# First pairs of a fused vision-text layer: weights awaited one by one, router weights centred ahead of the first projection, lower parts split by two engines, idle products on TensorE

## The chip, the cores and the metric

The kernel runs on one NeuronCore of a Trainium2 chip. The metric is the device time of one execution in microseconds (us), the median over several runs. Beside the runs there is one profiled execution, with a record of every instruction, of which a trace is read below.

The engines are named as in the profile: PE is TensorE (matrix products; PEld are its weight loads), DVE is VectorE, ACT is ScalarE, POOL is GpSimd, SP is SyncE, which only issues transfers here. They run side by side and wait for one another by semaphores; each works through its own list of instructions in order.

## The reference

For 128 images: cut into 143 patches and project them, put a class token in front, add a position term, append 32 text tokens (176 rows of 128 numbers per image), then one attention layer and one layer of eight experts, each on a normalised copy and added to its input.

```python
patches = x.reshape(B, C, PW, P1, PH, P2).transpose(0, 2, 4, 3, 5, 1).reshape(B, PW*PH, 768)
h = concat([cls, patches @ W.T + b], 1) + pos_emb
h = concat([h, txt], 1)                                   # (128, 176, 128)
xn = layernorm(h)
embs = relu(xn @ We1 + be1) @ We2 + be2
kq = relu(xn @ Wk1 + bk1) @ Wk2 + bk2;  K, Q = halves of kq
h = h + softmax(Q @ K.T) @ embs
y = layernorm(h).reshape(N, 128)                          # N = 22528
probs = softmax(y @ Wr, axis=0)
vals, idx = top_k(probs.T, 1024)                          # for each of 8 experts
out_e = gelu(y[idx] @ W1 + b1) @ W2 + b2
h = h + scatter_add(idx, vals * out_e)
```

## The kernel before, in words

The 128 images are taken as 64 pairs. Everything up to the router logits is done pair by pair; after the last pair come the search for each expert's 1024 rows and then the experts.

Some products need nearly full precision. Their operands are split into a rounded upper part (type fp32r, `..._hi`) and the difference as a lower part (`..._lo`); three products stand for one (lower weights by upper data, upper by upper, upper by lower; `product`, L387 to L389). So each x is rounded by ACT (`round_x`, L854) and its lower part is formed by POOL (`split_x`, L1469), in two halves of 858 numbers per partition. The weights of the patches, of the up projection (`wup`) and of the keys (`wkq`) are split once, by DVE (L1063 to L1073).

A pair runs through these stages, on different engines: `project` (18 products on PE, two halves of 9), `keep_hT` (ACT, L862, out of the accumulator), `turn_h` (PE, L548: rows back to tokens, by a matrix `turn_w` that holds the identity and, in 8 more columns, the centred router weights), `stats_h0` and `mean_variance` (DVE, L1121 and L1131), `rstd` (POOL, L1479 and L1481), `normalise_h0` (DVE, L1148: `xn`), `keep_h0` (DVE, L1157), `turn_xn` (PE, L559), `keep_xnT` (ACT, L926) and `split_xnT` (DVE, L1091), `up` (PE, 12 products), `relus` (ACT, L871 and L876), `split_hid0` (POOL) and `split_hid1` (DVE, L1086), `keys` (PE, 6 products), `embed` (PE, L588), then the attention, the residual and the second normalisation.

The stages of several pairs are interleaved by a function `step(t)` on each engine, for t = -3 up to 64: step t treats pair t in the attention, pair t+1 in `up`, pair t+2 in `turn_h`, pair t+3 in `project`. What does not exist yet (`there`) is left out, so the first three steps are the same list with gaps. The steps -3 to 1 are written out, then comes a loop, then six more steps. There is no planner; the order on each engine is the order in which the code is written.

Before the first step: SP issues the patch weights, x of pairs 0 and 1, and six weights; ACT issues eight small ones. These fourteen share one semaphore, `weights_loaded`, and whoever needs any of them waits for all (`16 * NW`, NW = 14). DVE sets constants, splits the patch weights, waits for all fourteen, splits `wup` and `wkq`, and then centres the router weights, which PE has summed in `centre_router` (L531); PE reaches that in `turn_h(0)`, after the whole projection of pair 0. POOL forms all lower parts of x. A buffer `xs` holds two pairs of x as they come; the parts `xs_hi`, `xs_lo` have room for one.

Of the kernel before, what the change touches and what calls it, by code (L numbers as in the profile page):

```python
# [22 lines left out]
D = 128  # L23
# [7 lines left out]
XD = D + 8  # L31
# [3 lines left out]
E = 8  # L35
# [23 lines left out]
def fusion_program(nc, x, txt, tok_w, tok_b, cls, pos, w_up, b_up, w_e2, w_e2t, b_e2, b_e2t, w_kq, b_kq,  # L59
# [17 lines left out]
    with ctx:  # L77
# [3 lines left out]
        def sem(name):  # L81
            return ctx.enter_context(nc.semaphore(name))
# [152 lines left out]

        s_w = sem("weights_loaded")
# [118 lines left out]
        NW = 14  # L355
# [54 lines left out]
        def _(sp):  # L410
# [103 lines left out]
        def _(pe):  # L514
            pe.wait_ge(s_wl, 1)
# [11 lines left out]
            def centre_router():  # L527

                pe.wait_ge(s_w, 16 * NW)
                pe.wait_ge(s_const, 1)  # L530
                pe.matmul(B[5][:, 0:E], ones_s[:], wr_s[:], start=True, stop=True).then_inc(s_cs, 1)  # L531
                pe.wait_ge(s_wc, 1)
                for m in range(2):
                    pe.matmul(B[7][:, m * E:(m + 1) * E], we2t_s[:, m, :], turn_w[:, D:XD], start=True, stop=True)
                pe.matmul(B[7][:, 2 * E:3 * E], be2t_s[:], turn_w[:, D:XD], start=True, stop=True
                          ).then_inc(s_ew, 1)

            def turn_h(t, par):

                pe.wait_ge(s_hT, t + 1)  # L540
                if isinstance(t, int) and t == 0:
                    centre_router()
                    pe.wait_ge(s_wl, 2)
                    pe.wait_ge(s_ht0, 1)
                turn_chunk(par, 0)
# [17 lines left out]
            def up(t):  # L563

                pe.wait_ge(s_xnl, t + 1)
                for m in range(4):
# [5 lines left out]
            def keys(t):  # L572

                for m in range(2):
# [59 lines left out]

            def step(t, par):
                if there(t):
                    keys(t)
                    embed(t)
# [209 lines left out]
        def _(act):  # L848
# [67 lines left out]
            def set_class_columns():  # L916
                act.wait_ge(s_w, 16 * NW)
# [9 lines left out]

            def step(t, par):
                if there(t + 2):
                    keep_hT(t + 2, par)  # L930
# [18 lines left out]
                if isinstance(t, int) and t == -3:  # L949
                    set_class_columns()  # L950
# [3 lines left out]
            for dst, src in ((tokb_s[:], tok_b), (cls_s[:], cls), (wr_s[:], wr), (turn_w[:, 0:D], ident),  # L954
                             (be2t_s[:], b_e2t), (ident_s[:], ident), (bup_s[:], b_up), (bkq_s[:], b_kq)):
                act.dma_start(dst, src).then_inc(s_w, 16)
            round_x(0, 0, 0)
# [90 lines left out]
        def _(dve):  # L1048
# [17 lines left out]
            dve.wait_ge(s_w, 16 * NW)  # L1066
            split = ((wup_s, wup_hi, wup_lo), (wkq_s, wkq_hi, wkq_lo))
            for w, w_hi, w_lo in split:
                last = dve.tensor_copy(w_hi[:], w[:])
            last.then_inc(s_wh, 1)  # L1070
            dve.wait_ge(s_wh, 2)
            for w, w_hi, w_lo in split:
                last = dve.tensor_tensor(w_lo[:], w[:], w_hi[:].bitcast(f32), ALU.subtract)  # L1073
            last.then_inc(s_wl, 1)
# [4 lines left out]
            dve.wait_ge(s_ew, 1)  # L1079
            dve.tensor_copy(we2_s[:, :, D:XD], B[7][:, 0:2 * E].rearrange("p (m e) -> p m e", m=2))  # L1080
            dve.tensor_copy(be2_s[:, D:XD], B[7][:, 2 * E:3 * E]).then_inc(s_ex, 1)
            dve.wait_ge(s_ex, 1)
# [105 lines left out]

            def step(t, par):
                if there(t):  # L1190
# [272 lines left out]
        def _(pool):  # L1463
            pool.wait_ge(s_const, 1)

            def split_x(t, par, half):
                pool.wait_ge(s_xh, 2 * t + 1 + half)
                part = slice(3 * half, 3 * half + 3)
# [28 lines left out]

            def step(t, par):
                if there(t + 3):
                    split_x(t + 3, 1 - par, 0)  # L1500
# [131 lines left out]
```

## Time and profile before

| | us |
|---|---|
| median of 3 runs | 1030.53 (1030.16 to 1034.3) |
| the profiled execution's own time | 1033.59 |
| its span, first to last instruction | 1031.8 |
| PE busy in the span | 903.2 |
| ACT, POOL, DVE busy | 717.8, 655.5, 647.2 |

Times in the rows below count from the start of the span. Matrix products overlap, so what one costs is read from the distance of two starts. A row of the chain of waits gives start, length and instruction of a piece of the chain that ended last; a row of the timeline gives start, length, engine, line, operation, what is written and read, how often, and in square brackets how long the engine had stood idle and for whom.

### The profile page before, as it was taken

To read this page: it belongs to the slowest core of one execution; us is meant where nothing else is said; L and a number is where in the kernel's file an instruction comes from. 1 tells how busy PE (TensorE), PEld (TensorE's weight loads), DVE (VectorE), ACT (ScalarE), POOL (GpSimd) and SP (SyncE) were. 2 spreads that over 40 slices of the span, in tenths; PEclk is the share of its full clock that TensorE was granted. 3 is DMA by queue.
4 is the path that set the end of the run, shared out by engine and by line. 5 is a ranking of instruction groups with operands and counts; after the bars stand their busy time and mean duration, and the time that the engine had idled before them with its cause. 6 is when DMAs were issued, how large, how long until landed. Compare 5 with 4: busy or idle time off the path is not lost.

```text
span 1031.8 us, 25016 instructions
## 1 busy us (share of the span) xinstructions
PE 903.2 (88%) x6744; PEld 854.8 (83%) x6744; DVE 647.2 (63%) x2326; ACT 717.8 (70%) x1705; POOL 655.5 (64%) x772
## 2 busy tenths in 40 slices
PE   4899999999999999999999999998544579997842
PEld 4799999999999999999999999998533357775641
DVE  3677777777777777777777777777456833311100
ACT  2588888888888888888888888886446234553211
POOL 3576776766766767767667667674100277878885
PEclk8999999999999999999999999999755569998966
DMA  6234344344343443443443444437220013333332
GB/s 199 79 105 134 109 116 123 106 120 121 106 130 111 111 129 109 117 122 107 118 122 106 129 112 109 131 103 234 64 37 0 16 51 39 42 41 44 37 38 23
DMA packets 108509, 99.33 MB, mean 96 GB/s; under 512 B 35263, under 2 KB 90047, under 8 KB 108223
## 3 DMA queue, kind: packets, MB, share of 16 engines
q1 hardware_dynamic: 96063, 90.36, 31.4%
q0 software_dynamic: 11264, 8.40, 6.1%
q10 hardware_dynamic: 1152, 0.20, 0.1%
q8 instruction: 15, 0.25, 0.1%
q14 instruction: 15, 0.12, 0.0%
HBM read 70.92 MB, written 27.98 MB: 96 GB/s over the span
## 4 chain that ended last, share of the span: by engine, by line
PE 75%; POOL 9%; DVE 7%; issue 5%; DMA 1%; ACT 1%; SPq 1%; DVEq 0%; ACTq 0%; POOLq 0%
PE bank L387 11%; PE bank L388 11%; PE bank L389 11%; PE bank L588 8%; POOL out L1539 7%; PE bank L548 4%; PE bank L631 4%; PE bank L598 4%; PE bank L623 3%; PE bank L809 3%; PE bank L627 3%; PE bank L821 2%; PE bank L559 2%; PE bank L601 2%; DVE reach L1264 1%
## 5 line engine op out<-in xcount | busy, mean ns | idle before, releaser
L1469 POOL TENSOR_TENSOR parts<-xs,parts 128x858 fp32r<-128x858 f32 x128 | 258.1, 2017 | 13.3 <-ACT parts L854 13.3
L871 ACT ACTIVATE shared<-bank,bup_s 128x352 f32<-128x352 f32 x256 | 134.6, 551 | 35.2 <-PE bank L389 35.2
L387 PE MATMUL bank<-parts 128*128 128x286 f32 x384 | 123.4, 321 | 12.0 <-POOL parts L1469 12.0
L1481 POOL TENSOR_TENSOR rs<-rs,half_s 128x3 f32<-128x3 f32 x128 | 119.1, 930 | 10.0
L854 ACT CAST parts<-xs 128x858 fp32r<-128x858 f32 x128 | 115.7, 904 | 12.9 <-PE bank L389 11.1
L1529 POOL DMA_INDIRECT xs<-xm_dram,row x64 | 62.9, 983 | 92.6 <-DVE row L1406 73.4
L1474 POOL TENSOR_TENSOR parts<-shared,parts 128x352 fp32r<-128x352 f32 x64 | 60.9, 951 | 94.4 <-ACT parts L876 94.4
L1539 POOL DMA_INDIRECT out<-lg_y,row x64 | 101.1, 1579 | 24.2 <-issue 18.3
L389 PE MATMUL bank<-parts 128*128 128x286 f32 x384 | 115.5, 301 | 0.0
L388 PE MATMUL bank<-parts 128*128 128x286 f32 x384 | 115.2, 300 | 0.0
L1479 POOL TENSOR_TENSOR rs<-mv,eps_s 128x3 f32<-128x3 f32 x128 | 25.1, 196 | 128.3 <-DVE mv L1131 128.3
L892 ACT ACTIVATE xm<-h,shift,rs 128x128 f32<-128x128 f32 x192 | 94.7, 494 | 16.8 <-POOL shift L1488 16.7
L588 PE MATMUL bank<-we_s,shared 128*128 128x136 f32 x768 | 99.3, 279 | 0.0
L588 PEld LDWEIGHTS bank<-we_s,shared 128*128 128x128 f32 x768 | 96.5, 190 | 0.0
L387 PE MATMUL bank<-xnT_hi,wup_lo 128*128 128x352 f32 x256 | 89.4, 349 | 1.3 <-DVE xnT_lo L1091 1.3
L387 PEld LDWEIGHTS bank<-parts 128*128 128x128 f32 x384 | 74.6, 194 | 12.2 <-issue 10.3
L882 ACT ACTIVATE kT<-bank,bkq_s 64x176 f32<-64x176 f32 (+1 forms) x192 | 66.9, 380 | 24.5 <-PE bank L389 23.7
L388 PE MATMUL bank<-xnT_hi,wup_hi 128*128 128x352 f32 x256 | 83.2, 325 | 0.0
L389 PE MATMUL bank<-xnT_lo,wup_hi 128*128 128x352 f32 x256 | 82.8, 323 | 0.0
L905 ACT ACTIVATE shared<-bank,nmax 128x176 f32<-128x176 f32 x192 | 76.0, 404 | 8.2 <-DVE nmax L1113 7.1
L1439 DVE TENSOR_TENSOR lg_y<-bank,b_s 128x512 f32<-128x512 f32 x16 | 11.1, 691 | 107.6 <-PE bank L821 77.4
L388 PEld LDWEIGHTS bank<-parts 128*128 128x128 f32 x384 | 74.5, 194 | 0.0
(209 smaller groups left out, 2534.9 us busy)
## 6 DMA issues: line engine op xcount, KB each, us to landing
xs<-in_x SPq DMA_DIRECT2D x128, 429.0 KB, 3.3
w_s<-in_w SPq DMA_DIRECT2D x2, 2048.0 KB
out<-h SPq DMA_DIRECT2D x64, 56.0 KB
xm_dram<-xm SPq DMA_DIRECT2D x64, 56.0 KB
out<-h SPq DMA_DIRECT2D x64, 55.5 KB
xm_dram<-xm SPq DMA_DIRECT2D x64, 55.5 KB
shared<-in_txt SPq DMA_DIRECT2D x64, 32.0 KB, 2.9
out<-h SPq DMA_DIRECT2D x64, 32.0 KB
```

The source lines that it names most:

```text
L387: pe.matmul(to, w_lo, x_hi, start=start, stop=False)
L388: pe.matmul(to, w_hi, x_hi, start=False, stop=False)
L389: return pe.matmul(to, w_hi, x_lo, start=False, stop=stop)
L588: last = pe.matmul(B[7][:, c * XD:(c + 1) * XD], chunk(hid[:, 2 + m, :], c), we2_s[:, m, :], start=(m == 0), stop=(m == 1))
L854: act.copy(xs_hi[:, part, :], xs[:, par, part, :]).then_inc(s_xh, 1)
L871: act.activation(hid[:, m, 0:2 * TOK], UP[m][:, 0:2 * TOK], ACT.Relu, bias=bup_s[:, m:m + 1]).then_inc(s_ra, 1)
L882: last = act.activation(kT[m * DA:(m + 1) * DA, to:to + n], B[2][0:DA, first:first + n], ACT.Identity, bias=bkq_s[0:DA, :])
L892: last = act.activation(xm[:, par, c, :], h1[:, par, c, 0:D], ACT.Identity, bias=shift[:, 1, c:c + 1], scale=rs2[:, 1, c:c + 1])
L905: act.activation(prob[:, c, :], scored, ACT.Exp, bias=nmax[:, c:c + 1], accum_out=rsum[:, c:c + 1]).then_inc(s_exp, 1)
L1469: pool.tensor_tensor(xs_lo[:, part, :], xs[:, par, part, :], xs_hi[:, part, :].bitcast(f32), ALU.subtract).then_inc(s_xl, 1)
L1481: pool.tensor_tensor(rs[:, 1, :], rs[:, 0, :], half_s[:, 0:3], ALU.pow).then_inc(s_r[1], 1)
L1539: pool.indirect_dma_start(out=rows_dram, in_=y[:, n % 4, c, :], in_offset=None, out_offset=bass.IndirectOffsetOnAxis(ap=row[:, e, 4 * q + ...
```

## The change

Nothing of the arithmetic changes. The order of the first three steps (t = -3, -2, -1) is written out by hand in a function `fill` on PE, ACT, DVE and POOL; from step 0 on the lists are as before.

- **Weights.** `weights_loaded` is split: `router_weights_loaded` (wr and the identity in `turn_w`), `class_token_loaded`, `up_weights_loaded`, and the other nine. SP issues `wup` ahead of x of pair 1. ACT issues four small loads at the start and the four others behind its first two roundings. The waits for the nine stand now in `router_of_embeddings` on PE, ahead of `keep_h0(0)` on DVE and ahead of `keep_xnT(0)` on ACT.
- **Router.** PE sums the router weights ahead of the first projection, and DVE centres them between its two halves of x of pair 0. The small products with We2 and be2 stay (`router_of_embeddings`), and are kept by DVE at the end of step -1.
- **Lower parts.** Of the first three pairs DVE forms four of the six halves: (0,0), (0,1), (1,1), (2,1); POOL (1,0) and (2,0).
- **Idle products.** PE starts with 30 products of a block of ones with itself, 128x128 in f32, as soon as DVE has set its constants; nothing reads their result.

```diff
--- before.py
+++ after.py
-        NW = 14
+        NW = 9
+        WARM = 30
...
             load_txt(0, 0)
+            sp.dma_start(wup_s[:], w_up).then_inc(s_wu, 16)
             load_x(1, 1)
-            for dst, src in ((wup_s[:], w_up), (we2t_s[:], w_e2t), (pos_s[:], pos), (wkq_s[:], w_kq),
+            for dst, src in ((pos_s[:], pos), (wkq_s[:], w_kq), (we2t_s[:], w_e2t),
                              (we2_s[:, :, 0:D], w_e2), (be2_s[:, 0:D], b_e2)):
...
         def _(pe):
+            pe.wait_ge(s_const, 1)
+            for n in range(WARM):
+                pe.matmul(B[2][:, 0:128], ones_s[:], ones_s[:], start=True, stop=True)
+            pe.wait_ge(s_wr, 32)
+            pe.matmul(B[5][:, 0:E], ones_s[:], wr_s[:], start=True, stop=True).then_inc(s_cs, 1)
             pe.wait_ge(s_wl, 1)
...
+            def fill(t, par):
+                if t == -1:
+                    turn_xn(0)
+                if t >= -2:
+                    turn_h(t + 2, par)
+                    turn_h_on(par)
+                project(t + 3, 1 - par, 0)
+                if t == -1:
+                    up(0)
+                project(t + 3, 1 - par, 1)
+                if t == -2:
+                    router_of_embeddings()
...
         @block.scalar
         def _(act):
...
+            def fill(t, par):
+                if t == -3:
+                    round_x(0, 0, 0)
+                    load((ident_s[:], ident), (be2t_s[:], b_e2t), loaded=s_w)
+                    round_x(0, 0, 1)
+                    load((bup_s[:], b_up), (bkq_s[:], b_kq), loaded=s_w)
+                    set_class_columns()
+                    round_x(1, 1, 0)
+                if t == -2:
+                    keep_hT(0, 0)
+                    round_x(1, 1, 1)
+                    round_x(2, 0, 0)
+                if t == -1:
+                    keep_hT(1, 1)
+                    act.wait_ge(s_w, 16 * NW)
+                    keep_xnT(0)
+                    round_x(2, 0, 1)
+                    relus(0)
+                    round_x(3, 1, 0)
...
+            load((wr_s[:], wr), (turn_w[:, 0:D], ident), loaded=s_wr)
+            load((tokb_s[:], tok_b), (cls_s[:], cls), loaded=s_cl)
...
         @block.vector
         def _(dve):
...
+            def split_x(t, par, half):
+                dve.wait_ge(s_xh, 2 * t + 1 + half)
+                wait(dve, s_xl, 2 * t + half)
...
+            split_x(0, 0, 0)
             dve.wait_ge(s_cs, 1)
             dve.scalar_tensor_tensor(out=turn_w[:, D:XD], in0=B[5][:, 0:E], scalar=-1.0 / D, in1=wr_s[:],
                                      op0=ALU.mult, op1=ALU.add).then_inc(s_wc, 1)
+            split_x(0, 0, 1)
+            dve.wait_ge(s_wu, 16)
+            split_weights(2, wup_s, wup_hi, wup_lo)
...
+            def fill(t, par):
+                if t == -2:
+                    stats_h0(0, 0)
+                    mean_variance(0, st1, mv1, s_st1, None, s_mv1)
+                    split_x(1, 1, 1)
+                    for c in range(3):
+                        normalise_h0(0, 0, c)
+                    dve.wait_ge(s_w, 16 * NW)
+                    keep_h0(0, 0)
+                    split_weights(3, wkq_s, wkq_hi, wkq_lo)
+                if t == -1:
+                    stats_h0(1, 1)
+                    mean_variance(1, st1, mv1, s_st1, None, s_mv1)
+                    split_xnT(0)
+                    split_x(2, 0, 1)
+                    normalise_h0(1, 1, 0)
+                    split_hid1(0)
+                    normalise_h0(1, 1, 1)
+                    normalise_h0(1, 1, 2)
+                    keep_h0(1, 1)
+                    keep_router_of_embeddings()
...
         @block.gpsimd
         def _(pool):
...
             def split_x(t, par, half):
                 pool.wait_ge(s_xh, 2 * t + 1 + half)
+                if isinstance(t, int) and t <= 3:
+                    pool.wait_ge(s_xl, 2 * t + half)
...
+            def fill(t, par):
+                if t >= -2:
+                    split_x(t + 3, 1 - par, 0)
+                    pool.wait_ge(s_mv1, t + 3)
+                    wait(pool, s_xn, t + 2)
+                    rstd(t + 2, mv1, rs1, s_r1)
+                if t == -1:
+                    split_hid0(0)
```

How the lists move, in rows of instructions (line numbers are each kernel's own; names in brackets are the semaphores an instruction waits for). PE at the end of the projection of pair 0, before; `bank` is an accumulator, `parts` the split x and weights, `shared` the projected x:

```order
L389 MATMUL bank<-parts 128x286
L531 MATMUL bank<-wr_s,ones_s 128x8 [waits constants_made,weights_loaded,hT_ready]
L534 MATMUL bank<-turn_w,we2t_s 128x8 [waits router_weights_centred]
L534 MATMUL bank<-turn_w,we2t_s 128x8
L535 MATMUL bank<-turn_w,be2t_s 128x8
L548 MATMUL bank<-turn_w,shared 128x136 [waits class_column_set,weights_split]
```

PE at its very start, in the change:

```order
L518 UNCONDITIONAL_BRANCH [waits barrier_Pool_Activation_PE_DVE_SP_release]
L522 MATMUL bank<-ones_s 128x128 [waits constants_made]
L522 MATMUL bank<-ones_s 128x128 x29
L524 MATMUL bank<-wr_s,ones_s 128x8 [waits router_weights_loaded]
L391 MATMUL bank<-parts 128x286 [waits x_halves_split,weights_split]
L392 MATMUL bank<-parts 128x286
```

The sum of the router weights stands now ahead of the first projection and behind the 30 idle products, and the products with We2 no longer stand ahead of the first `turn_h`.

DVE between its constants and the statistics of pair 0, before:

```order
L1063 CAST parts<-tokw_s 128x768 [waits patch_weights_loaded]
L1065 TENSOR_TENSOR parts<-tokw_s,parts 128x768 [waits weights_rounded]
L1069 CAST wup_hi<-wup_s 128x512 [waits weights_loaded]
L1069 CAST wkq_hi<-wkq_s 128x256
L1073 TENSOR_TENSOR wup_lo<-wup_s,wup_hi 128x512 [waits weights_rounded]
L1073 TENSOR_TENSOR wkq_lo<-wkq_s,wkq_hi 128x256
L1077 SCALAR_TENSOR_TENSOR turn_w<-bank,wr_s 128x8 [waits router_weights_summed]
L1080 COPY we_s<-bank 128x2x8 [waits router_of_embeddings_done]
L1081 COPY be_s<-bank 128x8
L1121 BN_STATS st<-bank 128x6 [waits h_turned,router_of_embeddings_kept]
```

The same place in the change:

```order
L1114 CAST parts<-tokw_s 128x768 [waits patch_weights_loaded]
L1116 TENSOR_TENSOR parts<-tokw_s,parts 128x768 [waits weights_rounded]
L1127 TENSOR_TENSOR parts<-xs,parts 128x858 [waits x_halves_rounded]
L1132 SCALAR_TENSOR_TENSOR turn_w<-bank,wr_s 128x8 [waits router_weights_summed]
L1127 TENSOR_TENSOR parts<-xs,parts 128x858 [waits x_halves_split,x_halves_rounded]
L1118 CAST wup_hi<-wup_s 128x512 [waits up_weights_loaded]
L1120 TENSOR_TENSOR wup_lo<-wup_s,wup_hi 128x512 [waits weights_rounded]
L1181 BN_STATS st<-bank 128x6 [waits h_turned]
```

Two halves of x have come in, the split of `wkq` and the router copies have gone from here, and the centring waits for PE's sum with the second half queued behind it.

DVE behind the statistics of pair 0, in the change:

```order
L1127 TENSOR_TENSOR parts<-xs,parts 128x858 [waits x_halves_split,x_halves_rounded]
L1208 TENSOR_SCALAR xn<-bank,mv,rs 128x128 [waits rstd1_ready]
L1208 TENSOR_SCALAR xn<-bank,mv,rs 128x128 x2
L1217 TENSOR_TENSOR shared<-bank,pos_s 128x408 [waits h_turned,weights_loaded]
L1118 CAST wkq_hi<-wkq_s 128x256
L1120 TENSOR_TENSOR wkq_lo<-wkq_s,wkq_hi 128x256 [waits weights_rounded]
```

The first of these rows is new here and so are the last two; the wait for the nine weights sits on the fourth.

## Rows read from the trace of the kernel before

**Rows 1.** The page: its first line.
```profile
span 1031.8 us, 25016 instructions
```

**Rows 2.** Stretches, core 0: us, PE, PEld, DVE, ACT, POOL busy, clock, DMA, GB/s.
```profile
0.00:10.00 10.00, 0.00 (x0) 0.00 (x0) 3.27 (x14) 3.10 (x3) 1.96 (x5) 1.00 0.76 236
...
40.00:50.00 10.00, 10.00 (x80) 9.99 (x79) 7.62 (x28) 7.46 (x20) 4.33 (x6) 1.00 0.35 102
...
200.00:700.00 500.00, 500.00 (x3797) 499.49 (x3797) 383.48 (x1324) 435.82 (x1100) 352.16 (x459) 1.00 0.42 116
```

**Rows 3.** Stretches again, where the granted clock moves.
```profile
18.00:19.00 1.00, 0.00 (x0) 0.00 (x0) 1.00 (x2) 0.00 (x0) 0.40 (x1) 0.95 0.50 199
...
25.50:26.00 0.50, 0.50 (x5) 0.50 (x4) 0.29 (x3) 0.00 (x0) 0.13 (x1) 0.78 0.28 62
...
32.00:33.00 1.00, 0.86 (x6) 0.63 (x4) 0.44 (x3) 0.10 (x1) 0.00 (x0) 0.73 0.68 100
```

**Rows 4.** Chain of waits, 19 to 46 us: start, length, piece.
```profile
23.66 0.92 PE bank L548 x4
...
27.04 1.99 POOL parts L1469
...
31.07 0.24 PE bank L388
...
42.83 0.13 PE bank L388
...
43.89 0.47 PE bank L548 x4
```

**Rows 5.** Timeline of the first 30 us.
```profile
2.58 0.06 DVE L1060 MEMSET minus_s<- 128x3 f32 x1
...
5.38 0.96 DVE L1065 TENSOR_TENSOR parts<-tokw_s,parts 128x768 fp32r<-128x768 f32 x1
...
8.38 0.91 ACT L854 CAST parts<-xs 128x858 fp32r<-128x858 f32 x1 [0.31 <-DMA xs<-in_x]
...
14.06 2.17 DVE L1069 CAST wup_hi<-wup_s 128x512 fp32r<-128x512 f32 x1 [7.72 <-DMA be_s<-in_b_e]
...
14.31 0.44 PE L388 MATMUL bank<-parts 128*128 128x286 f32 x1
...
14.55 0.44 PE L389 MATMUL bank<-parts 128*128 128x286 f32 x1
...
15.03 0.50 ACT L862 ACTIVATE shared<-bank,tokb_s 128x286 f32<-128x286 f32 x1 [0.51 <-PE bank L389]
...
19.41 1.02 PE L534 MATMUL bank<-turn_w,we2t_s 128*128 128x8 f32 x4 [3.43 <-DVE turn_w L1077]
...
25.87 0.19 POOL L1479 TENSOR_TENSOR rs<-mv,eps_s 128x3 f32<-128x3 f32 x1 [7.47 <-DVE mv L1131]
...
27.07 1.05 DVE L1148 TENSOR_SCALAR xn<-bank,mv,rs 128x128 f32<-128x128 f32 x3 [1.28 <-POOL rs L1481]
...
29.07 0.58 PE L387 MATMUL bank<-parts 128*128 128x286 f32 x1 [1.65 <-POOL parts L1469]
```

**Rows 6.** Timeline from 34 to 50 us.
```profile
34.14 0.43 PE L387 MATMUL bank<-xnT_hi,wup_lo 128*128 128x352 f32 x1 [1.27 <-DVE xnT_lo L1091]
...
37.01 2.37 DVE L1086 TENSOR_TENSOR parts<-shared,parts 128x352 fp32r<-128x352 f32 x1 [1.61 <-ACT parts L876]
...
39.43 0.43 PE L387 MATMUL bank<-parts,wkq_lo 128*128 128x352 f32 x1 [1.43 <-DVE parts L1086]
...
39.94 0.57 DVE L1157 TENSOR_TENSOR shared<-bank,pos_s 128x408 f32<-128x408 f32 x1
40.02 1.55 PE L588 MATMUL bank<-we_s,shared 128*128 128x136 f32 x12
...
49.59 0.55 DVE L1086 TENSOR_TENSOR parts<-shared,parts 128x352 fp32r<-128x352 f32 x1 [0.45 <-ACT parts L876]
```

**Rows 7.** Transfers issued up to 40 us: KB, us from issue to landing.
```profile
ident_s<-in_ident ACTq DMA_DIRECT2D x1, 64.0 KB, 7.8
```

More of the change, by code:

```diff
@@ L233, in fusion_program @@
         B = [ctx.enter_context(nc.psum_tensor(f"bank{n}", [128, 512], f32)) for n in range(8)]
+        s_wr = sem("router_weights_loaded")
+        s_cl = sem("class_token_loaded")
+        s_wu = sem("up_weights_loaded")
         s_w = sem("weights_loaded")
@@ L525, in project, with router_of_embeddings @@
                 last.then_inc(s_pj[half], 1)
-            def centre_router():
+            def router_of_embeddings():
                 pe.wait_ge(s_w, 16 * NW)
-                pe.wait_ge(s_const, 1)
-                pe.matmul(B[5][:, 0:E], ones_s[:], wr_s[:], start=True, stop=True).then_inc(s_cs, 1)
-                pe.wait_ge(s_wc, 1)
                 for m in range(2):
@@ L541, in turn_h @@
                 if isinstance(t, int) and t == 0:
-                    centre_router()
-                    pe.wait_ge(s_wl, 2)
+                    pe.wait_ge(s_wc, 1)
                     pe.wait_ge(s_ht0, 1)
@@ L565, in up @@
                 pe.wait_ge(s_xnl, t + 1)
+                if isinstance(t, int) and t == 0:
+                    pe.wait_ge(s_wl, 2)
                 for m in range(4):
@@ L572, in keys @@
             def keys(t):
+                if isinstance(t, int) and t == 0:
+                    pe.wait_ge(s_wl, 3)
                 for m in range(2):
@@ L633, in attend @@
                         last.then_inc(done, 1)
+            def fill(t, par):
[10 more added lines that the diff above has]
+                    router_of_embeddings()
             def step(t, par):
+                if isinstance(t, int) and t < 0:
+                    fill(t, par)
+                    return
                 if there(t):
@@ L916, in set_class_columns @@
             def set_class_columns():
-                act.wait_ge(s_w, 16 * NW)
+                act.wait_ge(s_cl, 32)
                 for k in range(2):
@@ L926, in keep_xnT, with load @@
                 act.copy(xnT_hi[:], B[6][:, 0:2 * TOK]).then_inc(s_xnT, 1)
+            def load(*weights, loaded):
+                for dst, src in weights:
+                    act.dma_start(dst, src).then_inc(loaded, 16)
+            def fill(t, par):
[17 more added lines that the diff above has]
+                    round_x(3, 1, 0)
             def step(t, par):
+                if isinstance(t, int) and t < 0:
+                    fill(t, par)
+                    return
                 if there(t + 2):
@@ L948, in step @@
                     round_x(t + 4, par, 0)
-                if isinstance(t, int) and t == -3:
-                    set_class_columns()
                 if there(t + 1):
                     relus(t + 1)
[L954 to L957, printed above, removed]
+            load((wr_s[:], wr), (turn_w[:, 0:D], ident), loaded=s_wr)
+            load((tokb_s[:], tok_b), (cls_s[:], cls), loaded=s_cl)
             steps(act, step)
@@ L1065, in _, with split_weights @@
             dve.tensor_tensor(tokw_lo[:], tokw_s[:], tokw_hi[:].bitcast(f32), ALU.subtract).then_inc(s_wl, 1)
[L1066 to L1074, printed above, removed]
+            def split_weights(k, w, w_hi, w_lo):
+                dve.tensor_copy(w_hi[:], w[:]).then_inc(s_wh, 1)
+                dve.wait_ge(s_wh, k)
+                dve.tensor_tensor(w_lo[:], w[:], w_hi[:].bitcast(f32), ALU.subtract).then_inc(s_wl, 1)
+            def split_x(t, par, half):
+                dve.wait_ge(s_xh, 2 * t + 1 + half)
+                wait(dve, s_xl, 2 * t + half)
+                part = slice(3 * half, 3 * half + 3)
+                dve.tensor_tensor(xs_lo[:, part, :], xs[:, par, part, :], xs_hi[:, part, :].bitcast(f32),
+                                  ALU.subtract).then_inc(s_xl, 1)
+            split_x(0, 0, 0)
             dve.wait_ge(s_cs, 1)
@@ L1078, in _, with keep_router_of_embeddings @@
                                      op0=ALU.mult, op1=ALU.add).then_inc(s_wc, 1)
[L1079 to L1082, printed above, removed]
+            split_x(0, 0, 1)
+            dve.wait_ge(s_wu, 16)
+            split_weights(2, wup_s, wup_hi, wup_lo)
+            def keep_router_of_embeddings():
+                dve.wait_ge(s_ew, 1)
+                dve.tensor_copy(we2_s[:, :, D:XD], B[7][:, 0:2 * E].rearrange("p (m e) -> p m e", m=2))
+                dve.tensor_copy(be2_s[:, D:XD], B[7][:, 2 * E:3 * E]).then_inc(s_ex, 1)
+                dve.wait_ge(s_ex, 1)
             def split_hid1(t):
@@ L1187, in residual @@
                 mean_variance(t, st2, mv2, s_st2, s_sh, s_mv2)
+            def fill(t, par):
[19 more added lines that the diff above has]
+                    keep_router_of_embeddings()
             def step(t, par):
+                if isinstance(t, int) and t < 0:
+                    fill(t, par)
+                    return
                 if there(t):
@@ L1496, in keep_logits @@
                                    ).then_inc(s_lg, 1)
+            def fill(t, par):
[6 more added lines that the diff above has]
+                    split_hid0(0)
             def step(t, par):
+                if isinstance(t, int) and t < 0:
+                    fill(t, par)
+                    return
                 if there(t + 3):
```

## The prediction

> **What bounds the kernel now.** I read the stretches first, since a change to the first pairs must be judged from that stage. From 40 us on PE is busy 10.00 of 10 us, and in the loop 500.00 of 500 us: there PE alone sets the pace, and nothing of its list changes. In the first 10 us PE does nothing [rows 2]. So the change is worth what it brings PE forward to the point from which it no longer waits. As that point I take the start of the first `embed`, at 40.02 us in a span of 1031.8 us [rows 1, 6]; whatever starts earlier there moves the rest of the span by as much, if its inputs keep up.
>
> Then the clock. The row of the granted clock says 1.00 at first, but products of 286 columns start 0.24 us apart at 14.31 and 14.55 [rows 5], as at 31.07, and 0.13 apart at 42.83 [rows 4]. So the first projection ran at 1.2 GHz; the column shows no level ahead of its first record. A mean of 0.95 in 18 to 19 us puts a fall at 18.9, 0.78 in 25.5 to 26 a rise at 25.7, 0.73 in 32 to 33 a rise at 32.5 [rows 3]. PE had worked since 19.41 before the first rise, since 29.07 before the second [rows 5]: 6.3 and 3.5 us.
>
> Then the chain and the timeline, for who is late in the first 40 us. DVE splits `wup` only at 14.06, when all fourteen weights are there, and takes 2.17 us for the rounding alone. PE waits 3.43 us for the centred router weights until 19.41, and the first `turn_h` ends at 24.58 (23.66 + 0.92). From 27.04 POOL splits for 1.99 us while PE stands until 29.07. `up` of pair 0 starts at 34.14, and the second half of `keys` at 39.43, behind a DVE split of 2.37 us that takes 0.55 us elsewhere [rows 4 to 6].
>
> **The change, part by part.** Times are in the profiled execution's count.
>
> *Idle products.* The constants are set at 2.64 (2.58 + 0.06), so PE starts at 2.7. No row shows a 128-column f32 product; the nearest, two of 136 columns, take 0.92 us at the low clock and 0.47 at the high one [rows 4], which makes 0.433 and 0.221 us each. With a rise 3.5 to 6.3 us after the start (6.2 to 9.0 us) 8 or 14.5 products are slow and the end is 11.0 or 12.4 us; if the clock never rises it is 15.7. I take 11.7, between the two that rows show. The x of pair 0 is there before: its second half landed at 8.38 [rows 5]. So the idle products cost some 2 us at the head, and pay by the doubled clock behind.
>
> *Router and pair 0.* The sum (0.25 us, my estimate from the small products of 19.41 to 20.43) now stands behind the idle products, and DVE waits for it with the second half of x and `wup` queued behind. DVE: centring to 12.15, second half to 13.25 (1.07 us: 0.96 for 768 columns, times 858/768 [rows 5]). PE: first half 11.8 to 13.0 (9 times 0.13), second 13.3 to 14.5, a stall of 0.3. `keep_hT` 0.50, `turn_h` three times 0.235: end at 15.9 against 24.58, 8.7 us earlier. Of that, 3.4 is the wait for the centring, 1.5 the products with We2 that stood in between, the rest clock and the shared splits.
>
> *From there to `up`.* Statistics and their hand-over take 1.29 us (24.58 to 25.87), the reciprocal root to the start of `xn` 1.20 (25.87 to 27.07) [rows 4, 5]: `xn` from 18.4, for 1.05 us, to 19.5. DVE's split of (1,1), 17.2 to 18.3, lies under POOL's root. Beside it: ACT rounds (1,0) for 0.91 from 13.1, POOL splits it to 16.1, PE projects to 17.3, and with (1,1) to 19.5, then the three router products (1.02 for two at the low clock; 0.75 to 1.5 us) to 20.5. `turn_xn` and `turn_h(1)` end at 21.5. POOL splits (2,0) from 18.4 to 20.4. DVE: `keep_h0` 0.57 to 20.1, `wkq` 0.65 (at 0.96 us per 768 columns, twice) to 21.1 since POOL holds it until 20.4, statistics of pair 1 to 22.7, `xnT_lo` 0.55 (as the split of 352 columns): `up` at 23.3 against 34.14, 10.8 us earlier.
>
> *From `up` to `embed`.* 2.87 us to the second rounded half (34.14 to 37.01), then the split: 0.55 us instead of 2.37, because POOL's next x half is now rounded only behind all of `relus` [rows 6]. Second half of `keys` at 26.7. What is late next is DVE's tail: `xn` and `keep_h0` of pair 1, 1.13 us (39.38 to 40.51 before), and the router copies, 0.3. `embed` at 28.2 against 40.02: 11.8 us.
>
> *What it costs when DVE and POOL collide.* Rows show such a collision: 2.37 us against 0.55 for the same split, 2.17 for a rounding beside POOL [rows 5, 6]. If POOL's root waits for DVE's split of (1,1), POOL's (2,0) and DVE's `wkq` move by up to 1.1 us and `up` starts at 24.2: 10.9 us in all. No row shows POOL held by DVE; I stay between the ends.
> The Trainium skill speaks against handing splits to DVE here (GPSIMD Engine Reference, Specifications): the two engines share their SBUF interfaces, with contention when a DVE instruction has two SBUF inputs, which all splits of x have. The trace agrees as far as DVE held by POOL goes (2.37 against 0.55 us). By that rule the sum would be 10.9, without it 11.8.
>
> *Weights.* `wup` ahead of x of pair 1: 717 KB behind 8.38 us at 236 GB/s, the mean of the first 10 us [rows 2], put (1,0) at 11.4 us, needed at 13.1. Four small loads are issued only at 8 to 9.3 us; the slowest row of that queue took 7.8 us [rows 7], so they land by 17.1, and the first wait for them is DVE's at 19.5. Cost nothing; that is the cover, and each us beyond 19.5 would cost one.
>
> *Sum.* 10.9 to 11.8, less or more 0.7 for the end of the idle products (11.0 to 12.4): 10.2 to 12.5, and I take 11.0. The span becomes 1020.8, the execution 1022.6 (1033.59 - 11.0; 1.8 us lie around the span). The median shown is 3.1 us below that execution. If those 3.1 us lie outside the first 40 us, the new median is 1019.5; if inside, only 8 us are to be had and it is 1022.5. I forecast 1020.5.
>
> **Rivals.**
> *A, DVE and POOL hold each other.* `wup` behind POOL's (1,0): statistics 0.8 us later. The root behind (1,1): 1.1. `wkq` in two instructions, each behind a POOL split: 2.0. Gain 11.0 - 3.9 = 7.1, time 1023.4. For it: the two long DVE rows. Against: the fill gives POOL only two halves of x instead of six.
> *B, the idle products do not raise the clock.* End at 15.7; DVE's second half to 17.2, projection at the low clock to 20.1, `turn_h` ends at 22.2: 2.4 us ahead there instead of 8.7. The shorter chain behind it adds 3.1, slow products up to the rise take 2.5 back: gain 3, time 1027.5. For it: products from 10.37 to 14.8 all ran slow. Against: two rises in the rows after 3.5 and 6.3 us of work, and 13 us of idle products would be more than either.
> *C, slower: the loop loses its fit.* The pairs start in another relation of ACT, POOL and transfers, and PE waits in each. From 11.0/64 = 0.17 us per pair on it eats the gain; at 0.25 us the kernel takes 1035.5. For it: POOL and ACT are busy 352 and 436 of 500 us in the loop, and their lists cross PE's many times. Against: PE waits 0.00 of 500 us now, the lists from step 0 on are the same, and PE as the slowest engine lets the others catch up within a few pairs.
> *D, given back at once.* x of pairs 3 to 5 is issued only as halves are split, and could be late for a PE that comes 11 us sooner: no gain, 1030.5. Against: (2,1), (3,0), (3,1) are released at 13.3, 16.1 and 18.3, 7 us or more before use, against 0.76 of the transfer engines busy in the first 10 us and 0.35 at 40 us [rows 2].
>
> **How the numbers follow.** The forecast (gain 8 to 13) 0.68, A 0.14, B 0.09, D 0.05, C 0.04. What a measurement of this kernel can tell from no change is about 0.5%, 5.2 us, so 1025.4 is the border. Faster: 0.68, 0.11 of A and 0.01 of B, 0.80; same: the rest of A and B, and D, 0.16; slower: C, 0.04. The forecast's own range is 1017.5 to 1023; for 8 in 10 with A and part of B I say 1017 to 1026.
>
> **What would show it.** Right: 30 products from 2.7 us whose distance halves on the way, an end near 11.7, the first `turn_h` ending near 16, `up` near 23, `embed` near 28, and from there PE without gaps at the same 40 to 1032 us distance. Wrong: products 0.43 us apart to 15.7 (B); DVE splits of 2 us and more ahead of `up` (A); gaps of PE inside the loop (C); PE waiting for x between 28 and 45 us (D).

## The result and the profile after

The changed kernel takes 1021.11 us (median of 4 runs, 1017.53 to 1022.0), the kernel before 1031.41 in the runs beside it: ratio 0.989, 95% interval 0.9874 to 0.9907. Forecast were 1020.5 us, and 1017 to 1026 for 8 in 10. The profiled execution took 1021.71 us, with this span (first line of its page of the profile), where [rows 1] had 1031.8:

```profile
span 1019.5 us, 25145 instructions
```

The stretches that answer to [rows 2] (us, PE, PEld, DVE, ACT, POOL busy, clock, DMA, GB/s):

```profile
0.00:10.00 10.00, 7.30 (x44) 7.30 (x45) 4.33 (x15) 3.33 (x6) 0.19 (x4) 1.00 0.67 233
40.00:50.00 10.00, 10.00 (x78) 9.88 (x77) 7.35 (x28) 8.75 (x23) 6.67 (x10) 1.00 0.41 118
200.00:700.00 500.00, 499.39 (x3790) 498.19 (x3789) 383.24 (x1325) 434.25 (x1099) 347.03 (x456) 1.00 0.43 119
```

PE is busy from the start, and in the loop as full as before: the gain was not eaten there. The 7.30 us of the first row are idle products, not work; that is the row's trap. The timeline of the first 30 us (start, length, engine, line, operation, and in brackets the idle time before and its releaser), which answers to [rows 5, 6]:

```profile
2.70 9.27 PE L522 MATMUL bank<-ones_s 128*128 128x128 f32 x60 [2.70 <-DVE minus_s L1111]
...
6.37 1.05 DVE L1127 TENSOR_TENSOR parts<-xs,parts 128x858 fp32r<-128x858 f32 x1 [0.84 <-ACT parts L881]
...
11.80 0.29 PE L524 MATMUL bank<-wr_s,ones_s 128*128 128x8 f32 x2
11.94 0.38 PE L391 MATMUL bank<-parts 128*128 128x286 f32 x1
12.12 0.17 DVE L1132 SCALAR_TENSOR_TENSOR turn_w<-bank,wr_s 128x8 f32<-128x8 f32 x1 [4.70 <-PE bank L524]
...
12.21 1.05 DVE L1127 TENSOR_TENSOR parts<-xs,parts 128x858 fp32r<-128x858 f32 x1
...
13.32 0.40 PE L391 MATMUL bank<-parts 128*128 128x286 f32 x1
...
15.36 0.96 PE L554 MATMUL bank<-turn_w,shared 128*128 128x136 f32 x6 [0.59 <-ACT shared L889]
...
17.39 1.02 DVE L1127 TENSOR_TENSOR parts<-xs,parts 128x858 fp32r<-128x858 f32 x1
...
17.55 0.91 POOL L1567 TENSOR_TENSOR rs<-mv,eps_s 128x3 f32<-128x3 f32 x1 [1.01 <-DVE mv L1191]
...
19.42 1.99 POOL L1557 TENSOR_TENSOR parts<-xs,parts 128x858 fp32r<-128x858 f32 x1
19.47 1.05 DVE L1208 TENSOR_SCALAR xn<-bank,mv,rs 128x128 f32<-128x128 f32 x3 [1.06 <-POOL rs L1569]
...
20.92 0.65 DVE L1118 CAST wkq_hi<-wkq_s 128x256 fp32r<-128x256 f32 x1
...
23.37 1.04 DVE L1127 TENSOR_TENSOR parts<-xs,parts 128x858 fp32r<-128x858 f32 x1
23.40 1.74 POOL L1569 TENSOR_TENSOR rs<-rs,half_s 128x3 f32<-128x3 f32 x1
23.51 0.43 PE L391 MATMUL bank<-xnT_hi,wup_lo 128*128 128x352 f32 x1 [0.52 <-DVE xnT_lo L1151]
...
26.39 0.53 DVE L1146 TENSOR_TENSOR parts<-shared,parts 128x352 fp32r<-128x352 f32 x1 [0.74 <-ACT parts L903]
...
28.04 0.15 DVE L1141 COPY be_s<-bank 128x8 f32<-128x8 f32 x1
...
28.34 1.63 PE L598 MATMUL bank<-we_s,shared 128*128 128x136 f32 x12 [0.47 <-DVE be_s L1141]
```

`up` starts at 23.51 instead of 34.14, `embed` at 28.34 instead of 40.02 [rows 6]: 11.7 us. DVE's last split ahead of `keys` takes 0.53 us instead of 2.37. POOL's first instruction of the root takes 0.91 us where [rows 5] had 0.19: it starts 0.16 us into DVE's split of (1,1), 17.39 to 18.41, and ends 0.05 behind it. The 1.74 of the second pair start together with a DVE split again. And the chain of waits (start, length, piece) shows what [rows 4] could not:

```profile
4.99 6.98 PE bank L522 x51
...
15.36 0.98 PE bank L554 x6
...
28.12 0.08 DVE be_s L1141
28.21 0.14 issue
28.34 1.63 PE bank L598 x12
```

From 7.42, when the first half of x was split (6.37 + 1.05), to 11.97 nothing holds the work back but the idle products. And `embed` waits for DVE's router copies, behind the whole of DVE's tail.

The span fell by 12.3, the first `embed` by 11.7. Behind it the instructions are the same, but not the time. The DVE row that takes `embed` out of its accumulator (count, min/median/max ns, first and last start) spans 690.7 us here

```profile
L1166 DVE TENSOR_TENSOR emb<-bank,be_s x64: 581/583/584, 30.0 to 720.7; 128x408 f32<-128x408 f32 x64
```

and 692.1 before:

```profile
L1106 DVE TENSOR_TENSOR emb<-bank,be_s x64: 581/583/584, 41.6 to 733.7; 128x408 f32<-128x408 f32 x64
```

### The profile page after: what moved, and what is told of

The parts are those of the page before. It is cut to its first block, busy times and chain, and to the rows that moved or that the text cites. A ratio compares the mean times of both kernels' runs of the same rounds, so it can differ in the third digit from the quotient of the medians.

```text
span 1019.5 us, 25145 instructions
## 1 busy us (share of the span) xinstructions
PE 906.7 (89%) x6804; PEld 858.0 (84%) x6804; DVE 646.2 (63%) x2330; ACT 717.6 (70%) x1705; POOL 647.3 (63%) x768
## 4 chain that ended last, share of the span: by engine, by line
PE 77%; POOL 9%; DVE 6%; issue 5%; ACT 1%; DMA 1%; DVEq 0%; SPq 0%; ACTq 0%; POOLq 0%
PE bank L391 11%; PE bank L392 11%; PE bank L393 11%; PE bank L598 9%; POOL out L1640 7%; PE bank L641 4%; PE bank L554 4%; PE bank L608 4%; PE bank L633 3%; PE bank L836 3%; PE bank L637 3%; PE bank L848 2%; PE bank L565 2%; PE bank L611 2%; DVE reach L1350 1%
## 5 line engine op out<-in xcount | busy, mean ns | idle before, releaser
L1557 POOL TENSOR_TENSOR parts<-xs,parts 128x858 fp32r<-128x858 f32 x124 | 250.3, 2019 | 16.2 <-ACT parts L881 16.1
L391 PE MATMUL bank<-parts 128*128 128x286 f32 x384 | 121.1, 315 | 0.7 <-DVE parts L1127 0.4
L393 PE MATMUL bank<-parts 128*128 128x286 f32 x384 | 113.5, 296 | 0.0
L392 PE MATMUL bank<-parts 128*128 128x286 f32 x384 | 113.1, 295 | 0.0
L391 PEld LDWEIGHTS bank<-parts 128*128 128x128 f32 x384 | 72.7, 189 | 1.3 <-DVE parts L1127 0.8
L392 PEld LDWEIGHTS bank<-parts 128*128 128x128 f32 x384 | 72.4, 189 | 0.0
```

The costliest lines, as they stand in the source:

```text
L391: pe.matmul(to, w_lo, x_hi, start=start, stop=False)
L392: pe.matmul(to, w_hi, x_hi, start=False, stop=False)
L393: return pe.matmul(to, w_hi, x_lo, start=False, stop=stop)
L1557: pool.tensor_tensor(xs_lo[:, part, :], xs[:, par, part, :], xs_hi[:, part, :].bitcast(f32), ALU.subtract).then_inc(s_xl, 1)
```

## The experiments

The first `embed` is the gauge. The distance from it to the end of the span is the same list of instructions in all kernels, and yet between 986.4 and 992.2 us, and the four runs of the changed kernel alone lie 4.5 us apart, so medians a few us apart do not tell two variants apart. The gauge has a scatter of its own, since each kernel has one profiled execution: the 30 idle products start at 2.70 us in all six kernels that have them, and end between 11.19 (e10) and 12.25 (e6), as the clock rises earlier or later. So a difference of less than about a us at `embed` counts only where it is read within a trace, from a common point such as the end of the idle products. `e8` and `e7` carry the 10 idle products of `e2`. The columns are starts in us of the span; the first `turn_h`, `up` and `embed` are those of pair 0. In the kernel before and in e5 only the first of the three parts of `turn_h` starts at the time given; the other two come near 23.5.

| | projection | `turn_h` | `up` | `embed` | span less `embed` | median us | ratio to before, 95% |
|---|---|---|---|---|---|---|---|
| before | 10.37 | 20.71 | 34.14 | 40.02 | 991.8 | 1030.54 to 1031.98 | |
| the change | 11.94 | 15.36 | 23.51 | 28.34 | 991.2 | 1021.11 | 0.9874 to 0.9907 |
| e1: no idle products | 7.71 | 12.63 | 21.02 | 25.85 | 991.9 | 1020.07 | 0.9856 to 0.9911 |
| e2: 10 idle products | 7.62 | 11.51 | 19.97 | 24.81 | 992.1 | 1016.89 | 0.9828 to 0.9876 |
| e3: splits on POOL | 12.16 | 15.38 | 23.87 | 28.72 | 992.2 | 1020.14 | 0.9852 to 0.9904 |
| e4: one wait | 15.40 | 20.62 | 28.79 | 33.62 | 988.9 | 1024.66 | 0.9904 to 0.9965 |
| e9: one wait, 45 idle | 14.81 | 18.25 | 26.40 | 31.23 | 987.1 | 1021.77 | 0.9877 to 0.9927 |
| e5: before, 30 idle | 12.14 | 20.78 | 34.19 | 40.08 | 987.2 | 1028.54 | 0.9965 to 0.9998 |
| e6: x rounded first | 12.39 | 15.81 | 23.96 | 30.63 | 986.4 | 1020.00 | 0.9869 to 0.9933 |
| e7: late centring, 10 idle | 7.96 | 13.26 | 22.59 | 27.41 | 990.3 | 1017.81 | 0.9838 to 0.9904 |
| e10: late centring, 30 idle | 11.19 | 14.41 | 22.57 | 27.38 | 991.1 | 1020.49 | 0.9855 to 0.9905 |
| e8: 10 idle, copies early | 7.58 | 11.53 | 20.29 | 24.48 | 986.9 | 1014.19 | 0.9813 to 0.9879 |

**Idle products: none, and 10.**

```diff
-        WARM = 30
+        WARM = 0        # e1;  e2: 10
```

> The change without its 30 idle products. Theory 1 (the idle products only hold PE and, through the wait for the router sum, DVE): the first projection starts near 7.5 us, when its x is split, instead of 11.94; it runs at the low clock, which rises some 3.5 to 6.3 us later, in or just behind it; turn_h(0) starts near 12.6 instead of 15.36 and the first embed near 25.7 instead of 28.34; time 1018 to 1019. Theory 2 (my prediction: they pay back what they cost by the doubled clock behind them): the first embed comes at 28.3 or later, time 1021 or more.

> The change with 10 idle products instead of 30: they end near 7.0 us at the low clock, just before the first half of x is split. Theory 1 (what counts is that PE works without a break ahead of the projection and doesn't hold it): the clock rises near 8 us as with 30, the projection starts near 7.5, turn_h(0) near 11.3, the first embed near 24.8 us, time 1017.5. Theory 2 (the later weights and x of pair 1 set the pace, so that PE's earlier start is lost in waits for transfers): the projection starts near 7.5, but the first embed stays at 27 to 28.3, time 1020 to 1021.

Without them, the timeline:

```profile
7.71 0.58 PE L391 MATMUL bank<-parts 128*128 128x286 f32 x1 [1.29 <-DVE parts L1127]
...
25.85 1.63 PE L598 MATMUL bank<-we_s,shared 128*128 128x136 f32 x12 [0.47 <-DVE be_s L1141]
```

With 10:

```profile
7.62 0.37 PE L391 MATMUL bank<-parts 128*128 128x286 f32 x1
...
24.81 1.63 PE L598 MATMUL bank<-we_s,shared 128*128 128x136 f32 x12 [0.47 <-DVE be_s L1141]
```

None is 2.5 us better than 30, and 10 are 3.5 better. The projection starts when x is split, at 7.6 to 7.7, in both. The distance from there to `turn_h` is 4.92 us without idle products, 3.89 with 10, 3.42 with 30. Without them 15 of the 18 products start 0.24 us apart; with 10 as with 30 nearly all are 0.13 to 0.14 apart, and the 0.47 between these two are waits, for the second half of x and for ACT, which rounds (1,0) ahead of `keep_hT`. So 30 buy 1.5 us and cost 4.2. Idle products are free only as long as PE would wait for x anyway.

**Lower parts all on POOL.** DVE's four calls of `split_x` are left out, and `fill` on POOL splits both halves ahead of each root.

```diff
-                if t >= -2:
-                    split_x(t + 3, 1 - par, 0)
+                split_x(t + 3, 1 - par, 0)
+                split_x(t + 3, 1 - par, 1)
+                if t >= -2:
```

> The change with all lower parts of x formed by POOL, as before (DVE's four halves undone). Theory 1 (the sharing is worth little here, since the idle products cover the first two halves and POOL's reciprocal root waits for DVE's split of (1,1) anyway): first embed at 28.5 to 29.1 us instead of 28.34, time 1021 to 1022. Theory 2 (the halved splitting time is a main part of the gain): four halves times 0.95 us later, first embed near 32, time 1025.

`embed` at 28.72: the sharing brings 0.4 us at most, and only 0.2 if counted from the end of the idle products (12.02 here, 11.80 in the change). With no split on DVE the two roots of POOL run free, by its timeline:

```profile
18.62 0.19 POOL L1561 TENSOR_TENSOR rs<-mv,eps_s 128x3 f32<-128x3 f32 x1
18.89 0.90 POOL L1563 TENSOR_TENSOR rs<-rs,half_s 128x3 f32<-128x3 f32 x1
...
24.86 0.19 POOL L1561 TENSOR_TENSOR rs<-mv,eps_s 128x3 f32<-128x3 f32 x1
25.13 0.86 POOL L1563 TENSOR_TENSOR rs<-rs,half_s 128x3 f32<-128x3 f32 x1
```

In the change 0.91 stands for the first 0.19, and 1.74 for the last 0.86: what DVE's splits take from POOL. But here POOL's own split of (1,1) stands ahead of the first root, which starts 1.07 later than in the change; so the hold costs no more than what the sharing saves.

**One wait for all weights again**, put ahead of the sum.

```diff
             pe.wait_ge(s_wr, 32)
+            pe.wait_ge(s_cl, 32)
+            pe.wait_ge(s_wu, 16)
+            pe.wait_ge(s_w, 16 * NW)
```

> The change with one wait for all weights again: PE's sum of the router weights waits for all thirteen small loads and wup, as the sum did before. The last of them (be2) was issued at 8.29 and lands near 14.6 us. Theory 1 (single waits are worth what the last load comes behind the idle products): sum at 14.7 instead of 11.8, everything behind it 2.7 later, first embed near 31, time 1024. Theory 2 (slack behind it swallows the wait): first embed within 0.7 us of 28.34, time 1021.

`embed` comes 5.28 us later, about twice what was expected. The wait itself is 3.2 (the sum at 14.98 instead of 11.80). The rest shows in the clock column of the stretches: PE stands from 11.56 to 14.98, the clock falls in that pause, and then

```profile
13.00:15.00 2.00, 0.02 (x1) 0.05 (x1) 0.00 (x0) 0.00 (x0) 0.00 (x0) 0.63 0.45 160
15.00:19.00 4.00, 4.00 (x17) 4.00 (x18) 2.17 (x4) 0.91 (x1) 0.00 (x0) 0.50 0.30 82
```

the projection runs at half the clock, 17 products in 4 us. To test that, the same kernel with 45 idle products, which reach over the wait:

```diff
-        WARM = 30
+        WARM = 45
```

> As the run with one wait for all weights, but with 45 idle products instead of 30, so that PE works through most of that wait (15 more at 0.107 us each by the records' pace of the high clock is 1.6 us; at two records a product 3.2 us). Theory 1 (half of that run's 5.28 us came from the clock, which fell in PE's pause of 3 us): the clock stays at 1.00 from the sum on, projection to keep_hT takes 2.9 us instead of 4.7, and the first embed starts at 31.0 to 32.0 instead of 33.62. Theory 2 (the 5.28 us are the wait alone and what queues behind it): the embed stays at 33.4 or later, whatever the clock does.

```profile
13.00:15.00 2.00, 2.00 (x20) 2.00 (x19) 0.01 (x1) 0.00 (x0) 0.00 (x0) 1.00 0.51 184
15.00:19.00 4.00, 3.41 (x24) 3.00 (x23) 2.16 (x4) 2.21 (x3) 1.60 (x1) 1.00 0.41 122
```

The sum starts at 14.67, without a wait, and the clock stays at 1.00. `embed` comes at 31.23, later by 2.89 than in the change, for a sum that is later by 2.87. So a wait at the head costs what it lasts, and the other 2.1 us of e4 were the clock. Here the idle products do pay: they fill a pause that would have cost the clock.

**Idle products alone**, put into the kernel before.

```diff
             pe.wait_ge(s_const, 1)
+            for n in range(30):
+                pe.matmul(B[2][:, 0:128], ones_s[:], ones_s[:], start=True, stop=True)
```

> The kernel before with the 30 idle products alone ahead of PE's list, nothing else changed. Theory 1 (PE's clock and start were not what bound the first 40 us; DVE's weights and POOL's splits were): the first projection starts near 11.9 instead of 10.37 and ends a little earlier, PE still waits for the centred router weights until 19.2 to 19.4, the first embed comes within 1 us of 40.02, time 1030 to 1032. Theory 2 (the raised clock is a main part of the gain): the first embed 2 to 4 us earlier, time 1027 to 1029.

`embed` at 40.08 (40.02 before): nothing, though the projection ran at the high clock. PE hurried into the same wait: DVE splits the weights beside POOL's splits of x,

```profile
14.69 2.52 DVE L1076 TENSOR_TENSOR wup_lo<-wup_s,wup_hi 128x512 fp32r<-128x512 f32 x1
...
17.14 2.21 DVE L1076 TENSOR_TENSOR wkq_lo<-wkq_s,wkq_hi 128x256 fp32r<-128x256 f32 x1
...
19.27 0.15 DVE L1080 SCALAR_TENSOR_TENSOR turn_w<-bank,wr_s 128x8 f32<-128x8 f32 x1
```

0.69 and 0.43 us in the change (13.64 and 21.60). The 2 us that the median fell (interval 0.9965 to 0.9998) lie behind the first `embed` in the profiled execution; what they come from stays open.

**The next x rounded ahead of the relus**, so that POOL splits beside DVE again.

```diff
-                    relus(0)
                     round_x(3, 1, 0)
+                    relus(0)
```

> The change with ACT's rounding of (3,0) ahead of relus(0) again, as before, instead of behind it. Theory 1 (the order keeps POOL's split of (3,0) off DVE's split of the second hidden half): POOL starts that split at 26.4 us, DVE's split of 352 columns takes 2.4 us instead of 0.53, the first embed comes at 30.2 instead of 28.34, time 1022.5 to 1023. Theory 2 (DVE, released at the same moment, gets in first): the split takes 0.55 us, the first embed stays at 28.3, time as the change, 1020 to 1021.

```profile
26.83 2.37 DVE L1146 TENSOR_TENSOR parts<-shared,parts 128x352 fp32r<-128x352 f32 x1 [0.73 <-ACT parts L903]
```

The split takes the 2.37 us of [rows 6], beside POOL's (3,0) from 26.81 to 28.82, and `embed` moves by 2.29, of which 0.45 is a later end of the idle products: 1.84 for the order of two lines. The median does not show it: in the profiled execution the distance to the end is 4.8 us shorter.

**Centring behind the projection**, with 10 idle products and with 30: the sum goes ahead of `turn_h(0)`, the centring behind the split of `wup`.

```diff
-            pe.wait_ge(s_wr, 32)
-            pe.matmul(B[5][:, 0:E], ones_s[:], wr_s[:], start=True, stop=True).then_inc(s_cs, 1)
...
+                if t == -2:
+                    pe.wait_ge(s_wr, 32)
+                    pe.matmul(B[5][:, 0:E], ones_s[:], wr_s[:], start=True, stop=True).then_inc(s_cs, 1)
                 if t >= -2:
                     turn_h(t + 2, par)
```

> The change with 10 idle products and with the router sum and the centring put back behind the first projection, DVE splitting both halves of x and wup before it. Theory 1 (the place of the centring is worth nothing once the weights are awaited singly: the sum lies in PE's wait for keep_hT): turn_h(0) within 0.3 us of the 11.51 of the kernel with 10 idle products, first embed 24.6 to 25.1, time 1017. Theory 2 (centring ahead is a part of the gain): sum and centring stand on the path for 0.5 to 0.8 us, first embed at 25.4 or later.

> The changed kernel with its 30 idle products, but the sum of the router weights behind the projection of pair 0, and the centring behind the splits of wup, as in the kernel before. Here both halves of x are split well before PE is free, and x cannot be late. Theory 1 (centring ahead is worth little once it no longer waits for all fourteen weights): the projection starts at 11.8 without a stall, the first turn_h at 14.9 to 15.5 instead of 15.36, the first embed at 27.9 to 28.8 instead of 28.34. Theory 2 (the sum and the centring behind the projection leave PE idle and lose the clock, as in the run with 10 idle products): the granted clock is below 1.00 in 15 to 19 us and the first embed is at 30 or later.

With 10 idle products (e7) `embed` comes 2.6 us later than in e2, far outside both theories, but more than the place of the centring differs between the two: x came later (its second half is split from 9.08 instead of 8.06), the first products are still 0.24 us apart, and the clock falls again:

```profile
15.00:17.00 2.00, 1.99 (x9) 1.99 (x10) 1.25 (x4) 0.00 (x0) 1.47 (x2) 0.55 0.62 186
```

With 30 (e10):

```profile
11.19 0.38 PE L391 MATMUL bank<-parts 128*128 128x286 f32 x1
...
13.65 0.28 PE L649 MATMUL bank<-wr_s,ones_s 128*128 128x8 f32 x2
...
27.38 0.82 PE L596 MATMUL bank<-we_s,shared 128*128 128x136 f32 x5 [0.46 <-DVE be_s L1142]
```

`embed` is 0.96 earlier than in the change. 0.61 of it is that the idle products ended earlier (11.19 against 11.80 for the sum); the other 0.35 is the sum and the stall of the second half of x, which are gone. So centring ahead of the projection is worth nothing here, even less, as theory 1 had it; `turn_h` and `embed` lie below its ranges by the earlier end of the idle products. What counted in the kernel before was what stood between projection and `turn_h`: DVE's splits of both weights (see the next section). Why the clock rose and fell at other times in e7 stays open: PE's pauses there (0.79 and 0.79 us) are no longer than in e2 (0.89 and 0.79), where it held.

**The best version:** 10 idle products, and the router copies on DVE right behind the split of `wkq`.

```diff
                     split_weights(3, wkq_s, wkq_hi, wkq_lo)
+                    keep_router_of_embeddings()
...
                     keep_h0(1, 1)
-                    keep_router_of_embeddings()
```

> The change with 10 idle products and with DVE's two copies of the router columns moved from the end of step -1 to right behind the split of wkq. Theory 1 (the first embed waits for DVE's tail, last of all for these copies): embed starts with the end of keys, near 24.2 instead of 24.81, time 1016 to 1016.5. Theory 2 (they take the place of the statistics of pair 1 on the path instead): up starts 0.3 us later than 19.97, embed at 24.5 or later, time 1017.

```profile
18.53 0.15 DVE L1141 COPY be_s<-bank 128x8 f32<-128x8 f32 x1
...
24.48 1.55 PE L598 MATMUL bank<-we_s,shared 128*128 128x136 f32 x12
```

`embed` no longer waits: it comes 4.19 us behind `up` instead of 4.84. `up` is 0.32 later than in e2 (x landed 0.24 later, and the copies stand ahead of the statistics), so 0.33 is left, between the two theories. Its 1014.19 us are the lowest median, with an interval (0.9813 to 0.9879) that overlaps the change's (0.9874 to 0.9907) only at its end. 3.9 us of its lead over the change are at the first `embed`; the other 3 lie behind it, and nothing shows that they come from the edit.

## Why the prediction was right, point by point

| step | predicted | measured |
|---|---|---|
| clock rises, idle products end | 6.2 to 9.0; 11.7 | about 8.0; 11.80 |
| first `turn_h` ends | 15.9 | 16.34 |
| `xn` of pair 0 | 18.4, held 19.5 | 19.47 |
| `up` | 23.3, held 24.2 | 23.51 |
| second split of the hidden part | 0.55 us | 0.53 |
| `embed` | 28.2 | 28.34 |
| gain in the first 40 us | 11.0 (10.2 to 12.5) | 11.7 |

- **The gauge** was right: what the first `embed` gained, the span gained (11.7 of 12.3). Rival C falls: PE is busy 499.39 of 500 us in the loop. Rival D falls: up to `embed` no engine waits for an x behind pair 0 (ACT waits 2.5 us for those of pair 0).
- **Idle products.** End and clock came as forecast (B falls); the statement that they "pay by the doubled clock behind" was wrong: 2.5 us are lost against none (e1). The step counted their cost as some 2 us and never set the gain beside it. The gain was in the rows: products stand 0.24 against 0.13 us apart, so 18 of them save 2 us at most. The cost was 4.2 us, since the x of pair 0 was ready earlier than in the kernel before: ACT issues only four loads ahead of its first rounding, which starts at 5.43 instead of 7.16.
- **Collision.** The prediction stood between a POOL that DVE holds and one that it does not. It is held: 0.91 us instead of 0.19, and 1.74 instead of 0.86, each beside a DVE split of 1.0 (e3 without them). That is the Trainium skill's contention (GPSIMD Engine Reference, Specifications), and the runs agree in both directions. `xn` came at the held end, 19.47. But the hold is 0.7 us of the 1.1 between the two ends; the rest is the first `turn_h`, which ended 0.4 later than forecast (mostly since its three parts took 0.98 us where 0.71 had been set). Yet `up` came 0.7 ahead of the held end, 24.2: statistics and mean of pair 1 took 1.1 us (21.95 to 23.04) where 1.6 had been set. Errors of opposite sign cancelled, and that `up` came within 0.2 us of 23.3 is luck. Rival A was right in its mechanism and wrong in its places: the `wup` split ended before POOL's (1,0) began at 14.53, and `wkq` took 0.65 and 0.43, the first of them beside POOL's (2,0).
- **DVE's tail** was named as what is late next, and was: `embed` waits for `be_s`. e8 gets 0.65 us of it behind `up`, and 0.33 in all.
- **Weights.** Up to `embed` the waits show only DVE's for the patch weights (1.3 us) and ACT's for the class token (1.6, with 3.2 us of idle time still behind it), so the cover held; e4 and e9 give its worth, a us for a us, plus the clock.
- **Where the 11.7 us arise.** 8.2 are there at the end of the first `turn_h` (24.58 to 16.34), 2.4 come from there to `up`, 1.1 from `up` to `embed`. The prediction's list for the first stage (3.4 for the centring, 1.5 for We2, "the rest clock and the shared splits") leaves out the largest part of that rest. The chain of the kernel before:

```profile
19.28 0.09 DVE turn_w L1077
...
20.86 0.65 PE bank L548 x2
21.51 0.24 PE bank L387
...
23.42 0.24 PE bank L389
```

Nine products of pair 1 stood between the first part of `turn_h` and the other two, 2.15 us (21.51 to 23.66); `fill` runs the three parts in one go. Nor are the 3.4 us the wait for the weights: all fourteen were there at 14.06 [rows 5], ahead of `keep_hT` at 15.03. PE waited for DVE's splits of them, 5.2 us (14.06 to 19.28) beside POOL's splits of x; the same four instructions take 2.2 in the change. No run puts either back by itself. Undone one at a time, the parts cost 2.9 us (the wait; 5.3 with the clock), 1.8 (the order on ACT) and 0.4 or less (the sharing); without the idle products `embed` comes 2.5 earlier. That does not add up to 11.7: the larger part is read from the rows and not tested.
- **Behind the loop.** The 0.6 us left of the span, and the 986.4 to 992.2 us of the table, lie in the drain of the last pairs and the search. The larger part is the search: from the last DVE row of `embed` to the end of the span it is 295.1 us in e6, 295.4 in e8, 298.1 in the kernel before, 298.8 in the change and 299.8 in e2 and e3. In the drain the granted clock falls, in the kernel before and in the change at different points. Two stretches of the kernel before (columns as above):

```profile
723.70:725.70 2.00, 2.00 (x11) 2.00 (x10) 1.10 (x3) 1.22 (x4) 0.00 (x0) 0.50 0.37 71
725.70:727.70 2.00, 2.00 (x11) 2.00 (x10) 0.49 (x2) 0.00 (x0) 0.00 (x0) 0.50 0.85 310
```

And of the change, where the mean of 0.65 in the second stretch puts the clock's return at 714.1:

```profile
710.70:712.70 2.00, 1.78 (x8) 1.45 (x9) 0.22 (x2) 1.80 (x9) 0.00 (x0) 0.50 0.21 56
712.70:714.70 2.00, 2.00 (x13) 2.00 (x12) 1.19 (x3) 0.84 (x2) 0.00 (x0) 0.65 0.50 157
```

By the DVE row of `embed`, the last pair comes 13.47 us behind the one before it in the kernel before, and 12.03 in the change; in the loop the distance is 10.9. That the clock makes this difference fits the rows and was not tested, and what decides it, and the length of the search, stays open. The prediction had no term for either; the spread of the table, 5.8 us, is as large as the forecast's own range (1017.5 to 1023). So that the median came within 0.6 us of the forecast is in part luck: the medians fell by 10.3 us, the profiled spans by 12.3.

## What to carry to other kernels

A warm-up on an engine may last only until its first real input is there: read that time from the timeline and count the products from it. A wait on an engine whose clock falls in pauses costs its length plus the clock of what follows, and filling it with idle work gets the second part back. Where a program has a stage in which one engine is full, judge an edit ahead of it by the first instruction of that stage, since the medians carry several us of other things.

## What the runs showed of the hardware

- POOL's small instructions are held by a DVE instruction with two inputs from SBUF as DVE's are by POOL's: a POOL instruction of 3 elements per partition took 0.91 us instead of 0.19 beside DVE's split of 1.02. No row of the kernel before had shown that direction.
- After a pause of 3.4 us the products of the projection ran at a granted clock of 0.50 (1.2 GHz) for 4 us and more (e4); after pauses of 0.89 and 0.79 us it stayed at 1.00 (e2), while it fell to 0.55 after 0.79 and 0.79 in e7.
- The clock column reads 1.00 in the first 10 us, although the records of the idle products are 0.213 us apart until about 8.0 and 0.107 behind it: the distance of two starts shows the clock, the column does not until its first record.
- When the clock rises is not the same from run to run: 30 idle products, started at 2.70 us in six kernels, ended between 11.19 and 12.25 us.
